# Attention's batch loop written out as nine bodies, and 4-bit weight codes spread by a ScalarE multiplication

### Which function is being tuned?

```python
x = L0_attn_hidden_states                      # [8, 512, 512] float32
x = _layernorm(x + _L0_attn_ref(x, w_qkv, w_o))
x = _layernorm(x + _L0_ffn_ref(x, gate_W_packed, gate_scales, up_W_packed, up_scales, down_W_packed, down_scales))

# _L0_attn_ref: 16 heads of 32, causal
qkv = einsum('bsh,oh->bso', hidden_states, w_qkv)
scores = where(causal, einsum('bhqd,bhkd->bhqk', q, k) * scale, min)
attn = einsum('bhqk,bhkd->bhqd', softmax(scores), v)
return einsum('bsh,oh->bso', attn, w_o)

# _L0_ffn_ref: hidden 512, MLP 4096
def dequant_nvfp4(W_packed, scales, block=32):  # two 4-bit codes per int32, low nibble first, codes drawn from 0 to 63
    idx = stack([W_packed & 15, W_packed >> 4 & 15])
    return NVFP4_LUT[idx] * scales              # 0, .5, 1, 1.5, 2, 3, 4, 6 and their negatives
gate, up = einsum('th,nh->tn', xt, Wg), einsum('th,nh->tn', xt, Wu)
out = einsum('tn,hn->th', gelu_tanh(gate) * up, Wd)
```

### What was edited?

The loop over batches is unrolled by the program that writes the kernel: each engine gets nine bodies (8 batches and the draining one) one behind another, and every semaphore wait has a constant. In feed-forward, ScalarE multiplies the codes of a unit in place by 2^9 + 2^21, which puts a copy of the code at bits 9 and 21; VectorE then needs two operations in place of four to form the bit pattern. VectorE waits for this multiplication (`spread_done`) instead of for the load, and the scratch for the bit pattern has two buffers.

```diff
-    def batches(eng, body):
-        body(0, True, False, True)
-        with eng.Fori(1, BATCH - 1) as b:
-            body(b, True, True, True)
-        body(BATCH - 1, True, True, False)
-        body(BATCH, False, True, False)
+    def batches(body):
+        for b in range(BATCH + 1):
+            body(b, b < BATCH, b > 0, b + 1 < BATCH)
...
-    bits_a = plan("bits_a", [P, 512], I32)
-    bits_b = plan("bits_b", [P, 512], I32)
+    bits = plan("bits", [P, 2, 512], I32)
...
         @block.scalar
+            def spread(k):
+                act.wait_ge(unit_loaded[k % 2], 48 * (k // 2 + 1))
+                act.activation(codes[:, k % 2, :], codes[:, k % 2, :], ACT.Copy,
+                               scale=float(2 ** 9 + 2 ** 21)).then_inc(spread_done, 1)
...
+            spread(0)
+            spread(1)
             gate_up_high(0, 0)
+            spread(2)
             for i in (0, 2, 6):
                 x_part(0, i, x_first)
             sums_high(0, 0)
...
             gate_up_high(0, 1)
             sums_high(0, 1)
+            spread(3)
+            spread(4)
             for j in range(QUADS):
...
                 if prep:
                     gate_up_high(j + 1, 1)
+                    spread(UNITS * (j + 1) + 2)
                     sums_high(j + 1, 1)
...
                 gelu(j, 1, 0)
+                if j + 2 < NG:
+                    spread(UNITS * (j + 2))
                 split_high(j, 1, 0)
...
                 gelu(j, 0, 1)
+                if j + 2 < NG:
+                    spread(UNITS * (j + 2) + 1)
...
         @block.vector
             def unpack_bits(k):
-                step = k * 4
-                dve.wait_ge(unit_loaded[k % 2], 48 * (k // 2 + 1))
-                if k:
-                    dve.wait_ge(w_made, 2 * k)
-                raw = codes[:, k % 2, :]
-                dve.scalar_tensor_tensor(bits_b[:, :], raw, 12, raw, ALU.logical_shift_left,
+                dve.wait_ge(spread_done, k + 1)
+                if k >= 2:
+                    dve.wait_ge(w_made, 2 * (k - 1))
+                sign = bits[:, k % 2, :]
+                dve.tensor_scalar(sign, codes[:, k % 2, :], 0x10001000, 3, ALU.bitwise_and,
+                                  ALU.logical_shift_left).then_inc(bit_step, 1)
+                dve.wait_ge(bit_step, 2 * k + 1)
+                dve.scalar_tensor_tensor(sign, codes[:, k % 2, :], 0x0E000E00, sign, ALU.bitwise_and,
                                          ALU.bitwise_or).then_inc(bit_step, 1)
-                dve.wait_ge(bit_step, step + 1)
-                dve.tensor_scalar(bits_a[:, :], bits_b[:, :], 0x00070007, 9, ALU.bitwise_and,
-                                  ALU.logical_shift_left).then_inc(bit_step, 1)
-                dve.tensor_scalar(bits_b[:, :], bits_b[:, :], 0x00080008, 12, ALU.bitwise_and,
-                                  ALU.logical_shift_left).then_inc(bit_step, 1)
-                dve.wait_ge(bit_step, step + 3)
-                dve.tensor_tensor(bits_a[:, :], bits_a[:, :], bits_b[:, :], ALU.bitwise_or).then_inc(bit_step, 1)
```

More of the change, by code:

```diff
@@ L325, in body @@
                         sp.dma_start(y[:], x_dram[bass.ts(b - 1, SEQ), :].rearrange("(t p) h -> p t h", p=P)).then_inc(y_loaded, 16)
-            batches(sp, body)
+            batches(body)
             sp.wait_ge(x1_stored, BATCH * 16 + STORED_CREDIT)
@@ L433, in body @@
                             use = (t_use(b, s - 1, k, cur, prev) if s else
-                                   t_use(b - 1, SLOTS - 1, k, True, not isinstance(b, int) or b > 1))
+                                   t_use(b - 1, SLOTS - 1, k, True, b > 1))
                             values(use, v_head[1], k)
@@ L441, in body @@
                             transpose_x1(x1T_use(b, t, cur), t)
-            batches(pe, body)
+            batches(body)
         @block.scalar
@@ L534, in body @@
                         copy(a_h[:, c, :], a_sum[:, :]).then_inc(a_high, 1)
-            batches(act, body)
+            batches(body)
         @block.vector
@@ L609, in body @@
                                 before = (t_use(b, s - 1, TT, cur, prev) if s else
-                                          t_use(b - 1, SLOTS - 1, TT, True, not isinstance(b, int) or b > 1))
+                                          t_use(b - 1, SLOTS - 1, TT, True, b > 1))
                                 dve.wait_ge(t_done, before)
@@ L660, in body @@
                         dve.tensor_scalar(var_eps[:, :], mean_var[:, :, 1], EPS, None, ALU.add).then_inc(var_done, 1)
-            batches(dve, body)
+            batches(body)
         @block.gpsimd
@@ L689, in body @@
                                            ALU.subtract).then_inc(x_split, 1)
-            batches(pool, body)
+            batches(body)
 TILE = 512
@@ L766, in feed_forward_phase @@
     unit_loaded = [sem("unit_loaded0"), sem("unit_loaded1")]
+    spread_done = sem("spread_done")
     bit_step, w_made, w_summed, w_high, d_high = (
@@ L1182, in unpack_bits @@
             def unpack_bits(k):
-                step = k * 4
-                dve.wait_ge(unit_loaded[k % 2], 48 * (k // 2 + 1))
-                if k:
-                    dve.wait_ge(w_made, 2 * k)
-                raw = codes[:, k % 2, :]
-                dve.scalar_tensor_tensor(bits_b[:, :], raw, 12, raw, ALU.logical_shift_left,
-                                         ALU.bitwise_or).then_inc(bit_step, 1)
-                dve.wait_ge(bit_step, step + 1)
-                dve.tensor_scalar(bits_a[:, :], bits_b[:, :], 0x00070007, 9, ALU.bitwise_and,
-                                  ALU.logical_shift_left).then_inc(bit_step, 1)
-                dve.tensor_scalar(bits_b[:, :], bits_b[:, :], 0x00080008, 12, ALU.bitwise_and,
-                                  ALU.logical_shift_left).then_inc(bit_step, 1)
-                dve.wait_ge(bit_step, step + 3)
-                dve.tensor_tensor(bits_a[:, :], bits_a[:, :], bits_b[:, :], ALU.bitwise_or).then_inc(bit_step, 1)
+                dve.wait_ge(spread_done, k + 1)
[6 more added lines that the diff above has]
+                dve.scalar_tensor_tensor(sign, codes[:, k % 2, :], 0x0E000E00, sign, ALU.bitwise_and,
+                                         ALU.bitwise_or).then_inc(bit_step, 1)
             def unpack_scale(k):
-                dve.wait_ge(bit_step, 4 * (k + 1))
+                dve.wait_ge(bit_step, 2 * (k + 1))
                 if k >= UNITS:
                     wait_split(dve, k - UNITS)
-                value = bits_a[:, :].bitcast(F16).rearrange("p (n e) -> p e n", e=2)
+                value = bits[:, k % 2, :].bitcast(F16).rearrange("p (n e) -> p e n", e=2)
                 for e in range(2):
```

### What did one profiled run look like?

How to read it: one execution, slowest core, us unless ns; L and a number is a source line. 1 busy time by engine, 2 the same in 40 slices (tenths; PEclk the granted TensorE clock), 3 DMA queues, 4 the chain that set the end, 5 groups by cost and what they waited for, 6 DMA issues and landing times.

```text
span 2923.7 us, 42074 instructions
## 1 busy us (share of the span) xinstructions
PE 2748.1 (94%) x13314; PEld 2293.6 (78%) x13314; DVE 1770.7 (61%) x3727; ACT 1256.7 (43%) x2934; POOL 845.0 (29%) x988
## 2 busy tenths in 40 slices
PE   4999999999993799999899999999999999999998
PEld 3888788788872687777688888888888888888886
DVE  3787787787885999999643333353333345333334
ACT  2877777677772333443332222232222233222221
POOL 1433343333331344444331111132111123111112
PEclk9999999999996899999999999999999999999999
DMA  5556556556643655555464433436443345434341
GB/s 174 148 145 177 156 144 184 141 148 173 162 123 123 238 196 213 196 203 215 172 232 178 161 163 140 184 144 238 158 179 146 158 166 195 187 130 194 130 175 63
DMA packets 140028, 493.45 MB, mean 169 GB/s; under 512 B 11568, under 2 KB 44464, under 8 KB 115248
## 3 DMA queue, kind: packets, MB, share of 16 engines
q1 hardware_dynamic: 139824, 491.11, 48.8%
HBM read 356.84 MB, written 134.22 MB: 168 GB/s over the span
## 4 chain that ended last, share of the span: by engine, by line
PE 52%; DVE 13%; issue 2%; DMA 1%; POOL 0%; SPq 0%; ACT 0%; DVEq 0%; POOLq 0%; ACTq 0%
PE bank L934 17%; PE bank L935 17%; PE bank L936 17%; DVE acc L1233 2%; DVE bits_a L1192 1%; DVE hid L1252 1%; DVE w_d L1206 1%; DVE bits_b L1189 1%; DVE bits_b L1194 1%; DVE wg L1217 1%; DVE wd L1222 1%; DVE w_g L1206 1%; DVE wu L1217 1%; DMA x_next<-x1T_scratch 1%; DVE w_u L1206 1%
## 5 line engine op out<-in xcount | busy, mean ns | idle before, releaser
L1414 POOL TENSOR_TENSOR inter_l<-hid,inter_h 128x512 fp32r<-128x512 f32 x256 | 350.1, 1368 | 1355.1 <-ACT inter_h L1037 1355.1
L1233 DVE TENSOR_TENSOR acc<-acc,bank 128x512 f32<-128x512 f32 x512 | 349.1, 685 | 308.6 <-PE bank L936 299.6
L682 POOL TENSOR_SCALAR probs<-probs,row_inv 128x128 f32<-128x128 f32 (+3 forms) x512 | 263.0, 532 | 542.0 <-DVE row_inv L602 542.0
L934 PE MATMUL bank<-wd,inter_h 128*128 128x512 f32 x1024 | 400.3, 391 | 6.6 <-DVE acc L1233 6.5
L935 PE MATMUL bank<-wd,inter_h 128*128 128x512 f32 x1024 | 398.9, 390 | 0.0
L936 PE MATMUL bank<-wd,inter_l 128*128 128x512 f32 x1024 | 398.9, 390 | 0.0
L934 PE MATMUL bank<-bx_h,wu 128*128 128x512 f32 x896 | 350.0, 391 | 20.7 <-ACT u_u L1037 10.2
L934 PE MATMUL bank<-bx_h,wg 128*128 128x512 f32 x896 | 352.6, 394 | 13.3 <-ACT bank L1037 11.7
L1252 DVE TENSOR_TENSOR hid<-hid,bank 128x512 f32<-128x512 f32 x192 | 131.6, 686 | 383.7 <-PE bank L936 381.5
L935 PE MATMUL bank<-bx_l,wg 128*128 128x512 f32 x896 | 350.4, 391 | 0.0
L936 PE MATMUL bank<-bx_h,wg 128*128 128x512 f32 x896 | 350.3, 391 | 0.0
(11 more groups left out here) (144 smaller groups left out, 5061.0 us busy)
## 6 DMA issues: line engine op xcount, KB each, us to landing
wg<-w_scratch SPq DMA_DIRECT2D x48, 1792.0 KB, 8.8
wu<-w_scratch SPq DMA_DIRECT2D x48, 1792.0 KB, 12.8
wd<-w_scratch SPq DMA_DIRECT2D x48, 1024.0 KB, 4.9
qk_scratch<-qk_stage SPq DMA_DIRECT2D x64, 512.0 KB, 2.9
q_st<-qk_scratch SPq DMA_DIRECT2D x128, 256.0 KB, 5.0
k_st<-qk_scratch SPq DMA_DIRECT2D x128, 256.0 KB, 7.1
w_scratch<-wg SPq DMA_DIRECT2D x16, 1792.0 KB, 8.8
w_scratch<-wu SPq DMA_DIRECT2D x16, 1792.0 KB, 5.8
```

Source lines behind the costliest of these rows:

```text
L682: pool.tensor_scalar(p, p, row_inv[:, h % 4, k:k + 1], 1.0, ALU.mult, ALU.mult).then_inc(norm_done, 1)
L934: pe.matmul(out, a(0), b(0), start=start, stop=False, skip_group_check=True)
L1233: dve.tensor_tensor(a, a, d_bank[n % 2][:, :], ALU.add).then_inc(d_added, 1)
L1414: pool.tensor_tensor(inter[1][:, m, t, :], hid[:, 2 * m + t, :], f32(inter[0][:, m, t, :]), ALU.subtract).then_inc(inter_split, 1)
```

### How fast was the old version?

| | us |
|---|---|
| device time, median of 3 runs | 2920.22 |
| lowest and highest run | 2919.53, 2923.66 |
| the profiled execution, its own time | 2925.44 |
| the profiled execution, its span | 2923.7 |
| TensorE busy in the span | 2748.1 (94%) |
| VectorE busy | 1770.7 (61%) |
| ScalarE busy | 1256.7 (43%) |
| GpSimd busy | 845.0 (29%) |

### What did the forecast say?

TensorE was taken to set the pace in both phases, with the change acting on what interrupts it. Terms: 34 us from turns + 11 from unpacking - 2 at feed-forward's start = 43 us, giving 2877 us, range 2862 to 2893.

### Did it help?

Faster: a run takes 1.7% less time than it did.

| | before | after |
|---|---|---|
| device time, median of 4 runs, us | 2920.09 | 2872.06 |
| lowest and highest run, us | 2919.53, 2923.66 | 2870.99, 2874.11 |
| the profiled execution, its own time, us | 2925.44 | 2874.11 |
| the profiled execution, its span, us | 2923.7 | 2872.3 |

The ratio is 0.9834, with a 95% interval of 0.9817 to 0.9851: faster by 48.0 us, or 1.7%. The profiled execution of before took 2925.44 us, longer than its other runs, so the two traces stand 51.4 us apart.

What follows compares the result with a forecast made beforehand.

Steps and rivals of the forecast that it cites:

- 34 us from the loop: Attention: straight bodies remove the five turns of the batch loop, 34 us, all on the path.
- 11 us from the unpacking: Feed-forward's first sweep: VectorE falls below TensorE's 29.9 us, giving 1.0 us a group over some 11 groups, 11 us.
- 2 us lost at the start of feed-forward: Start of feed-forward: spreads ahead of the split of x may wait for the third unit's codes; 2 us lost net.
- 6.9 us a turn: Attention: 81 matmuls take 14.3 of 28 us around two turns, so each costs about 6.9 us, lower clock included.
- ScalarE's idle time of 19.1 us: Attention: idle time waiting for nothing shown, nearly all ahead of the exponential, is what a backward branch leaves.
- The strongest case against the forecast: Code fetching stalls straight bodies too, plus two joints (2 x 6.9 us); ScalarE waits eat first-sweep gain: 2934 us; slower 0.03.
- The forecast's price of 1.29 us for the two removed operations: Feed-forward's unpacking: dropping VectorE operations of 0.595 and 0.692 us saves 1.29 us a unit, 3.9 us for three units.

### Why was the prediction right, and which of its terms were small?

The change did two things at once: it wrote the batch loop of attention out as straight code, and it moved part of the unpacking of weight codes from VectorE to ScalarE. The prediction was 2877 us, made of 34 us from the loop, 11 us from the unpacking and 2 us lost at the start of feed-forward; measured were 2872.06 us against 2920.09, 48.0 us. The whole forecast came out 5 us short: two terms were a little small, and one was too pessimistic.

**Main cause: the loop's five turns, about three quarters of the gain.** With the loop alone put back the kernel took 2908.08 us, 36.0 us more. In its trace attention lost 35.0 us in five steps of 6.8 to 7.4 us, each where the engines jump back to the head of the loop, and no step of that kind between them; some 2 us were won back elsewhere. With the straight bodies alone, and the old unpacking, the kernel took 2886.73 us, 33.9 less than the kernel before beside it (2920.61). The prediction had read 6.9 us a turn and 34 us in all from two of these stops, counting the matmuls missing there at the pace of the surroundings. That step was right. Counting matmuls, not the gaps alone, also caught the time at the lower clock behind each stop: the granted clock was 0.86 and 0.79 as the mean of the two stretches of before, and is 1.00 now.

**The cost belongs to the turn, not to the waits on register values.** The change also turned every computed semaphore value into a constant, and this could have been the gain. Call lag how much later an operation of attention starts than in the kernel after the change. With the loop put back on all engines, and with it all the register waits, the lag grew by 0.6 us at most within any of the six looped bodies. With two bodies in each pass of the loop, so with two turns and all the register waits, the kernel took 2892.55 us. Attention lost 14.7 us where the waits as the cause would have given 34, and it stopped at the two turns, which cost 6.3 and 4.6 us; 2.9 us more were a late transfer of q.

**What a turn is made of.** An engine's stall at the turn shows as idle time that no other engine ends: with the loop on VectorE alone 6.4 us a turn on VectorE (32.1 us over five), with the loop on all engines 3.9 us on ScalarE (19.6 us over five). With the loop on VectorE alone the kernel took 2914.63 us, with the loop on every engine except VectorE 2890.93 us. So VectorE's turns alone cost no less than all together (42.6 and 36.0 us), and without them 18.9 us remain: the stalls run beside each other and the longest sets the price. The 18.9 us are about the sum of ScalarE's own stalls (18.8 us), but the lag grew by uneven 1.3 to 5.4 us a turn, and ScalarE was not looped alone; that its stall sets this remainder is likely, not shown.

The prediction took ScalarE's idle time of 19.1 us as the mark of the jump. It is one, but not the stall that set the time; VectorE's was. The profile of before hides it, as it puts three of VectorE's five stops (19.4 of 30.9 us) down to ScalarE's exponential:

```profile
DVE row_inv L602 <- ACT probs L494: 19.4, 3, 6.9
DVE row_inv L602 <- issue: 11.5, 2, 6.3
```

One of these stops in the trace of before, ScalarE's and VectorE's lines in order of time:

```profile
566.97 0.22 ACT L494 ACTIVATION_READ_ACCUMULATOR probs<-probs,neg_max 128x1 f32 x1
...
571.96 0.40 ACT L494 ACTIVATE probs<-probs,neg_max 128x128 f32<-128x128 f32 x1 [3.98 <-issue]
...
575.17 0.18 DVE L602 RECIPROCAL row_inv<-row_sum 128x4 f32<-128x4 f32 x1 [6.67 <-ACT probs L494]
```

The reciprocal reads the sums of the head before, which ScalarE had finished at 567.2 us, ahead of the stop; and ScalarE ran again 3.2 us before VectorE did. The stop was VectorE's own.

The transfers of code bunch at the turns. In the 10 us around each of the five turns one of the two DMA queues for instructions moved 6 or 7 packets in the trace of before and 3 or 4 with the loop on VectorE alone; in such stretches of the kernel after it moved none or one. The Trainium skill, "Runtime: NRT & Kernel Launch", section "Instruction fetch mechanics", says that prefetch of instructions is purely sequential and that a taken branch whose target is no longer in the small instruction window must fetch it from memory before execution goes on. This case's traces agree: these packets come at the turns, and the same body runs with 0.0 us of such idle time on ScalarE when it stands straight behind the one before. The Trainium skill, "Advanced Engine Details and Errata", section "Control Flow Timing", gives about 51 ns for an unconditional branch and about 108 ns for one with a comparison; the turns here took 3.9 and 6.4 us, so the jump itself is not what costs.

**The fear that straight code would stall too did not come true.** The strongest case against the forecast was that the stalls are the fetching of code as such and remain. The joints that had been turns show none in the kernel after: 72 and 73 matmuls in the 12 us from the heads of batches 4 and 5 on, at full clock.

**The unpacking: the mechanism right, the term short by 3 us.** The forecast was that VectorE, busy 30.6 of the 30.9 us of a group in the first sweep, would fall to 26.7 us, below TensorE's 29.9, so that each group gains 1.0 us. Measured: VectorE 26.6 us a group (302.10 us in 340, at 29.93 us a group), and TensorE without a gap. With the old unpacking put back the kernel took 2886.73 us, 14.7 more, and VectorE was back at 99%; in the traces, the stretch from the first addition of a down product to the end of the wait at the sweep's joint is 13.8 us shorter after the change than before. The term was short in both of its factors. A group took 31.1 us before, not the 30.9 that the forecast had from the matmuls of 100 us, so it gains 1.2 us. And 13 groups gain, not 11: over them the traces draw 16.6 us apart. Of this 3.0 us are lost again in the group behind them, which took 26.9 us before and takes 29.9; the forecast had no such loss. That 11 us came so near 13.8 is thus in part luck.

**The start of feed-forward: the sign right, 0.7 us lost in place of 2.** From the first load of codes to the first addition took 79.3 us before and 80.0 after. This is the sum of two larger things. ScalarE's third multiplication stood ahead of its split of x, and waited 6.0 us for its codes and scales, while the queue moved 4.1 MB between 887 and 902 us (0.5 MB of it theirs); VectorE waited 6.1 us for ScalarE in turn. With this one instruction behind the split of x the kernel took 2867.13 us, 4.9 us less, and the start 74.3 us: this gain of 5.0 us over the kernel before is what the lighter unpacking is worth there, and the order of ScalarE's work had given it back.

**What a pair of traces can't tell.** The traces stand 37.9 us apart in attention, 3.5 of them at one place inside batch 1 where ScalarE waited 3.4 us for a transfer of q. With the loop put back on all engines that step didn't return, and the profiled execution of before had taken 2925.44 us against a median of 2920.09. A like wait of 3.4 us stands in batch 5 of the kernel with two bodies a pass. So it is no fixed part of the loop's cost, but it can come in any single trace; what makes the transfer late isn't shown.

**The parts don't add up exactly.** Taken out of the kernel after, straight bodies and new unpacking are worth 36.0 and 14.7 us; put into the kernel before (2920.61 us beside these runs) they are worth 33.9 and 12.5. Their sum is 50.7 or 46.4 us where both together gave 48.0. The prediction added its terms without such a difference, and this was good to 3 us.

**Open.** With the loop on VectorE alone the kernel was 6.6 us slower than with the loop on all engines; one wait of 2.5 us of ScalarE for a load is part of it, the rest was not explained. With two bodies a pass 4.8 us were lost behind attention, where the code is the same; ScalarE's waits for codes were 4.0 us longer there, and why the codes came later was not found.

### What carries over to other kernels?

A hardware loop whose body is long cost several microseconds at each turn here (3.9 on ScalarE, 6.4 on VectorE), and engines that work in lock step pay the longest of these stalls once a turn, with slower matmuls behind it. Look for joint stops at equal distances in which an engine waits for nothing, or for something that had long been done, count the work missing in them at the pace beside them, and multiply by the turns (passes less one). Where writing the loop out on every engine is too much code, write it out on the engine with the longest stall: without VectorE's turns the cost fell from 36 to 19 us.

When work moves to a slack engine, its waits move along. An in-order engine that waits for a transfer holds back all that stands behind it in its order, so the moved instruction belongs behind the work whose data are there already.

### What did the runs show of the hardware that I had not expected?

- The stall at a turn differs by engine though the loop is the same: 6.4 us on VectorE, 3.9 us on ScalarE. It did not grow with the body: with two batches in each pass the two stalls were 5.7 and 4.1 us on VectorE, 4.1 and 2.9 us on ScalarE. A shorter body was not tried.
- The same 128x512 int32 mask and shift took VectorE 0.43 us at the start of feed-forward and 0.77 us on average in the first sweep, the combining operation 0.69 and 0.97 us. One of the longer ones lies beside GpSimd's work: at 1126.97 us the mask and shift took 1.04 us while GpSimd's subtraction ran from 1126.43 to 1127.72, and the combining operation right behind it took 0.69 us. That GpSimd is the cause was not tested. The forecast's price of 1.29 us for the two removed operations was taken from rows of the same stretch and so had this in it.
